# A layer norm, feed-forward and windowed attention kernel: both of its ends rearranged

## The edit

The three loads of the query, key and value weights move from ScalarE's queue into SyncE's, behind the first two groups of x, and the prologue's orders on TensorE, ScalarE and VectorE change: weight transposes stand elsewhere, ScalarE normalises group 1, the casts of the constants come later, and TensorE turns z before it folds the value weights. In slot -1 ScalarE writes the masks ahead of its copies of the queries. Slots 16 and 17 and the last quad of slot 15 are replaced by a written out epilogue on every engine. In it the last group's second layer runs in two halves of one sequence each: statistics, normalisation, turn, mix, the three products, the gating, the sum and a store for each half. The half's squares are ScalarE's and its differences and sums VectorE's; for group 14 the difference and the sum are VectorE's too. The statistics of the last group's first two tiles are laid beside the sums of the last quad. The helpers that the slots share with the epilogue are the same code, moved out (`factor`, `output`, `products`, `normalise`, `high`, `products_out`, `by_factor`, `low`, `output_sum`), and are left out here.

```diff
-LAST = GROUPS + 1
+LAST = GROUPS - 1
...
         def each_slot(slot):
 
             slot(-1, -1, (QUADS - 1,))
-            for s in range(LAST + 1):
+
+            for s in range(GROUPS - 1):
                 slot(s, s, range(QUADS))
+            slot(GROUPS - 1, GROUPS - 1, range(QUADS - 1))
...
         @block.sync
         def _(sp):
+            def weights_in(part):
+                c = slice(1024 * part, 1024 * part + 1024)
+                sp.dma_start(wqkv_st[:, c], w_qkv[:, c]).then_inc(s_wqkv[part], 16)
+
             sp.dma_start(x[:, 0:TILES, :], x_tiles[:, 0:TILES, :]).then_inc(s_load0, 16)
             sp.dma_start(cst[:, 0:128], consts[:, 0:128]).then_inc(s_ident, 16)
             sp.dma_start(ffn_st[:, 1, :], w_k).then_inc(s_ffn_weights, 16)
             sp.dma_start(ffn_st[:, 0, :], w_r).then_inc(s_ffn_weights, 16)
             sp.dma_start(ffn_st[:, 2, :], w_v).then_inc(s_ffn_weights, 16)
             sp.dma_start(x[:, TILES:2 * TILES, :], x_tiles[:, TILES:2 * TILES, :]).then_inc(s_load1, 16)
+            weights_in(0)
+            weights_in(1)
             sp.dma_start(cst[:, 128:], consts[:, 128:]).then_inc(s_const, 16)
+            weights_in(2)
             sp.dma_start(wout_st, w_out.rearrange("(j p) c -> p j c", p=128)).then_inc(s_wout, 16)
             sp.dma_start(x[:, 2 * TILES:, :], x_tiles[:, 2 * TILES:, :]).then_inc(s_loadrest, 16)
 
@@ -209,7 +227,14 @@
 
             slot(-2, -2, ())
             each_slot(slot)
-            sp.wait_ge(s_store, 16 * GROUPS)
+            rows = slice(TILES * (GROUPS - 2), TILES * (GROUPS - 1))
+            sp.wait_ge(s_x[1], GROUPS - 1)
+            sp.dma_start(out_tiles[:, rows, :], x[:, rows, :]).then_inc(s_store, 16)
+            for h in range(2):
+                rows = slice(TILES * (GROUPS - 1) + 2 * h, TILES * (GROUPS - 1) + 2 * h + 2)
+                sp.wait_ge(s_ex, h + 1)
+                sp.dma_start(out_tiles[:, rows, :], x[:, rows, :]).then_inc(s_store, 16)
+            sp.wait_ge(s_store, 16 * (GROUPS + 1))
...
+            def epilogue():
+                last, gg = QUADS * GROUPS - 1, GROUPS - 2
+
+                def turn_half(bank, h):
+                    pe.wait_ge(s_ey, h + 1)
+                    take(bank)
+                    for i in range(2):
+                        op = pe.transpose(ps[:, bank, 128 * i:128 * i + 128], y[0][:, 2 * h + i, :], ident)
+                    op.then_inc(s_eyTp, 1)
+                    holder[bank] = (s_eyT, h + 1)
+
+                def k_half(bank, h):
+                    pe.wait_ge(s_emix, 2 * h + 1)
+                    take(bank)
+                    mm(ps[:, bank, 0:SEQ], ffn_wT[:, 1, :], kact[0][:, half(h)], start=True, stop=True).then_inc(s_ekp, 1)
+                    holder[bank] = (s_erelu, h + 1)
+
+                def by_tile_half(bank, h, src, weights, done, freed):
+                    take(bank)
+                    for i in range(2):
+                        c = slice(SEQ * h + 128 * i, SEQ * h + 128 * i + 128)
+                        op = mm(ps[:, bank, 128 * i:128 * i + 128], src[:, c], weights, start=True, stop=True)
+                    op.then_inc(done, 1)
+                    holder[bank] = (freed, h + 1)
+
+                def r_half(bank, h):
+                    pe.wait_ge(s_emix, 2 * h + 2)
+                    by_tile_half(bank, h, xr[0], ffn_wT[:, 0, :], s_erp, s_eth)
+
+                def v_half(bank, h):
+                    pe.wait_ge(s_ekact, h + 1)
+                    by_tile_half(bank, h, kact[0], ffn_wT[:, 2, :], s_evp, s_egv)
+
+
+                holder[0] = holder[1] = (s_exp, 2 * last + 2)
+                factor(7, last)
+                turn(0, y[1], s_yTp[1], gg + 1, s_y[1], s_yT[1])
+                output(6, last - 1)
+                turn_half(1, 0)
+                products(last)
+                ffn_k(7, 1, gg)
+                ffn_r(0, 1, gg)
+                output(6, last)
+                k_half(1, 0)
+                r_half(2, 0)
+                ffn_v(3, 1, gg)
+                v_half(4, 0)
+                turn_half(5, 1)
+                k_half(7, 1)
+                r_half(0, 1)
+                v_half(1, 1)
...
             def prologue():
                 pe.wait_ge(s_ident, 16)
...
                 turn(6, y[0], s_yTp[0], 1, s_y[0], s_yT[0])
+                transposed_weights(0)
                 ffn_k(7, 0, 0)
                 ffn_r(6, 0, 0)
-                transposed_weights(0)
+                transposed_weights(1)
                 ffn_v(7, 0, 0)
-                transposed_weights(1)
-                transposed_weights(2)
                 pe.wait_ge(s_trc, 5)
                 folded_qk(0)
                 folded_qk(1)
                 turn(6, y[0], s_yTp[0], 2, s_y[0], s_yT[0])
+                transposed_weights(2)
+                turn(7, z, s_zTp, 1, s_z, s_zT)
                 pe.wait_ge(s_trc, 7)
                 pe.wait_ge(s_wout, 16)
                 folded_vo(0, (4, 5))
-                turn(7, z, s_zTp, 1, s_z, s_zT)
                 pe.wait_ge(s_zsplit, 1)
...
             prologue()
             each_slot(slot)
+            epilogue()
...
-            for part in range(3):
-                act.dma_start(wqkv_st[:, 1024 * part:1024 * part + 1024], w_qkv[:, 1024 * part:1024 * part + 1024]
-                              ).then_inc(s_wqkv[part], 16)
...
+            def epilogue():
+                last, gg = QUADS * GROUPS - 1, GROUPS - 2
+
+                def turned_half(bank, h):
+                    act.wait_ge(s_eyTp, h + 1)
+                    act.activation(yT[0][:, h, 1:], ps[:, bank, 0:SEQ], ACT.Copy).then_inc(s_eyT, 1)
+
+                def relu_half(bank, h):
+                    act.wait_ge(s_ekp, h + 1)
+                    act.activation(kact[0][:, half(h)], ps[:, bank, 0:SEQ], ACT.Relu).then_inc(s_erelu, 1)
+
+                def square_half(h):
+                    act.wait_ge(s_erelu, h + 1)
+                    act.activation(kact[0][:, half(h)], kact[0][:, half(h)], ACT.Square).then_inc(s_ekact, 1)
+
+                def tanh_half(bank, h):
+                    act.wait_ge(s_erp, h + 1)
+                    act.activation(tanh_r[0][:, half(h)], ps[:, bank, 0:SEQ], ACT.Tanh, scale=0.5).then_inc(s_eth, 1)
+
+                normalise(GROUPS, 1, y[1], gg, s_y[1])
+                turned(0, 1, gg)
+                high(last)
+                turned_half(1, 0)
+                products_out(last)
+                relu(7, 1, gg)
+                tanh(0, 1, gg)
+                relu_half(1, 0)
+                square_half(0)
+                tanh_half(2, 0)
+                turned_half(5, 1)
+                relu_half(7, 1)
+                square_half(1)
+                tanh_half(0, 1)
...
             def prologue():
...
                 scaled_weights(0)
-                relu(7, 0, 0)
                 scaled_weights(1)
-                tanh(6, 0, 0)
                 weights_out(0)
                 weights_out(1)
-                scaled_weights(2)
-                for b in range(2, 6):
-                    weights_out(b)
+                relu(7, 0, 0)
+                tanh(6, 0, 0)
+                weights_out(2)
+                weights_out(3)
+                act.wait_ge(s_norm1, 1)
+                for i in range(TILES):
+                    op = act.activation(y[0][:, i:i + 1, :], x[:, TILES + i:TILES + i + 1, :], ACT.Identity,
+                                        scale=nscale[:, TILES + i:TILES + i + 1], bias=nbias[:, TILES + i:TILES + i + 1])
+                op.then_inc(s_y[0], 1)
                 folded_out(0)
                 act.wait_ge(s_mix[0], 1)
                 turned(6, 0, 1)
+                scaled_weights(2)
                 folded_out(1)
+                weights_out(4)
+                weights_out(5)
                 turned_z(7, 0)
                 folded_vo_out(0, (4, 5))
...
                         for i in range(2):
                             act.wait_ge(s_shift, 2 * quad + 3 + i)
                             act.activation(P[(q + 1) % 2][:, i, :], S[:, i, :], ACT.Exp).then_inc(s_exp, 1)
+                    if s < 0:
+                        masks(q)
                     ahead, heads = heads_of(s, q)
                     for j, h in enumerate(heads):
                         query_out(2 + j, g + ahead, h)
...
+                    if s >= 0 and scored(s, q) and scored(s, q + 1):
+                        masks(q)
...
             prologue()
             each_slot(slot)
+            epilogue()
...
+            def last_statistics(h):
+
+                dve.wait_ge(s_outadd, TILES * (GROUPS - 1) + 2 * h + 2)
+                yield from link(moments(0, GROUPS - 1, (2 * h, 2 * h + 1)))
+                for i in (2 * h, 2 * h + 1):
+                    op = dve.bn_aggr(mean_var[:, i, :], stats[:, i, :])
+                yield from link(op)
+                yield from linked(scale_and_bias(2 * h, 2 * h + 2))
+
+            def epilogue():
```

(189 more changed lines are left out.)

11 lines of the change are left out of this document (6 added, 5 removed).

## The computation

```python
def mix(x, W_r, W_k, W_v, mu_r, mu_k):           # x: (32, 256, 128)
    x_prev = concatenate([zeros, x[:, :-1, :]], axis=1)
    xr = mu_r * x + (1 - mu_r) * x_prev
    xk = mu_k * x + (1 - mu_k) * x_prev
    return sigmoid(xr @ W_r.T) * (square(relu(xk @ W_k.T)) @ W_v.T)

def attn(x, gamma, W_qkv, W_gates, b_gates, W_out):
    xn = rms_norm(x, gamma)
    q, k, v = heads(xn @ W_qkv)                  # 16 heads of 64
    # blocks of 32 queries see their own block and the one before, 33 keys at most
    out = softmax(mask(q @ k.T / 8)) @ v
    out = out * sigmoid(xn @ W_gates + b_gates)
    return out @ W_out

x = x + 0.5 * mix(layernorm(x), ...)             # first feed-forward layer
x = x + attn(layernorm(x), ...)
x = x + 0.5 * mix(layernorm(x), ...)             # second, the same weights
```

## The kernel as it stood

| | |
|---|---|
| time, median of 3 | 891.49 us (889.33 to 894.25) |
| profiled execution | 891.55 us, span 889.7 us, granted clock 0.982 |
| TensorE matmul busy | 828.1 us (93%) |
| VectorE busy | 718.2 us (81%) |
| ScalarE busy | 608.6 us (68%) |
| GpSimd busy | 102.4 us (12%) |
| chain that ended last | PE 54%, DVE 31%, ACT 10% |
| TensorE busy in 0 to 20 us | 4.46 us |
| TensorE busy in 60 to 80 us | 15.73 us, granted clock 0.83 |
| TensorE busy in 865 to 875 us | 3.15 us, granted clock 0.78 |
| TensorE busy in 875 to 889.7 us | 6.47 us, granted clock 0.62 |

### One profiled run, no edit

The page is one execution under the profiler, slowest core; times in us unless marked ns, Lnnn a source line. Parts: engine busy times, 40 slices in busy tenths (PEclk is TensorE's granted clock), DMA queues, the critical chain, the costliest instruction groups (busy, mean ns, idle before and its releaser), DMA issues.

```text
span 889.7 us, 17185 instructions
## 1 busy us (share of the span) xinstructions
PE 828.1 (93%) x6557; PEld 593.6 (67%) x6557; DVE 718.2 (81%) x2090; ACT 608.6 (68%) x1164; POOL 102.4 (12%) x96
## 2 busy tenths in 40 slices
PE   3788999999999999999999999999999999998873
PEld 2555766677767766776677767776777767765552
DVE  4677888888879888888888888888987888878842
ACT  2565768777786868677786868768686876757431
POOL 0000010111111111011111111111111111010102
PEclk9998999999999999999999999999999999999986
DMA  9200000000000000000000000000000000000000
GB/s 257 75 24 1 1 25 1 25 13 24 9 28 2 13 25 13 25 13 25 1 13 25 13 25 13 24 14 24 2 13 25 13 24 14 24 14 1 13 1 24
DMA packets 19169, 20.28 MB, mean 23 GB/s; under 512 B 1936, under 2 KB 13200, under 8 KB 19088
## 3 DMA queue, kind: packets, MB, share of 16 engines
q1 hardware_dynamic: 17936, 17.59, 6.3%
q10 hardware_dynamic: 1152, 1.59, 0.6%
HBM read 6.86 MB, written 4.19 MB: 12 GB/s over the span
## 4 chain that ended last, share of the span: by engine, by line
PE 54%; DVE 31%; ACT 10%; issue 2%; DMA 1%; POOL 0%; SPq 0%; POOLq 0%; DVEq 0%
PE ps L446 13%; PE ps L397 10%; PE ps L420 5%; DVE P L887 4%; PE ps L242 4%; ACT P_hi L584 4%; DVE m_half L846 4%; ACT t L502 4%; PE ps L235 4%; PE ps L265 3%; PE ps L267 3%; PE ps L266 3%; DVE shift_rows L855 3%; DVE d_half L865 2%; PE ps L426 2%
## 5 line engine op out<-in xcount | busy, mean ns | idle before, releaser
L446 PEld LDWEIGHTS ps<-fold_vo,U 128*128 128x128 f32 x2048 | 241.2, 194 | 7.0 <-ACT U L612 3.8
L446 PE MATMUL ps<-fold_vo,U 128*128 128x128 f32 x2048 | 243.0, 278 | 2.4 <-ACT U L612 2.2
L584 ACT ACTIVATE P_hi<-P 128x1024 f16<-128x1024 f32 x64 | 67.7, 1058 | 171.8 <-DVE P L887 171.8
L502 ACT ACTIVATE t<-ps 128x512 f32<-128x512 f32 x256 | 145.0, 603 | 12.0 <-PE ps L267 3.4
L612 ACT ACTIVATE U<-ps 128x512 f32<-128x512 f32 x256 | 132.4, 617 | 15.3 <-PE ps L426 15.3
L846 DVE TRANSPOSE_TENSOR_REDUCE m_half<-ps 128x16 f32<-128x512 f32 x128 | 89.5, 710 | 55.4 <-PE ps L397 49.1
L397 PE MATMUL ps<-t,zT 128*32 128x512 f32 x1024 | 124.7, 605 | 2.8 <-ACT ps L605 2.8
L898 DVE TENSOR_TENSOR P_lo<-P,P_hi 128x1024 f16<-128x1024 f32 x64 | 78.0, 1219 | 39.6 <-ACT P_hi L584 39.6
L265 PE MATMUL ps<-zT_hi,fold_qk_lo 128*128 128x512 f32 x256 | 101.3, 396 | 1.9 <-DVE zT_lo L702 1.9
L267 PE MATMUL ps<-zT_hi,fold_qk_hi 128*128 128x512 f32 x256 | 100.9, 394 | 0.0
L266 PE MATMUL ps<-zT_lo,fold_qk_hi 128*128 128x512 f32 x256 | 100.4, 392 | 0.0
(11 more groups left out here) (98 smaller groups left out, 1203.5 us busy)
## 6 DMA issues: line engine op xcount, KB each, us to landing
z_own<-z_parts SPq DMA_DIRECT2D x16, 256.0 KB, 2.3
out_dram<-x SPq DMA_DIRECT2D x16, 256.0 KB, 2.3
z_prev<-z_parts SPq DMA_DIRECT2D x16, 192.0 KB, 2.5
t<-in_L_attn_W_qkv_dram ACTq DMA_DIRECT2D x3, 512.0 KB, 8.0
z_prev<-z_parts SPq DMA_DIRECT2D x16, 48.0 KB, 2.1
x<-in_L_attn_x_dram SPq DMA_DIRECT2D x2, 256.0 KB, 6.6
t<-in_L_attn_W_out_dram SPq DMA_DIRECT2D x1, 512.0 KB, 9.7
cst<-in_constants_dram SPq DMA_DIRECT2D x1, 280.0 KB, 10.1
```

Of the source, the lines that this page charges most:

```text
L446: op = mm(work(q, "out")[:, 0:128], U[:, h, :, :].rearrange("p b q -> p (b q)"), fold_vo[:, h, :], start=(h == 0), stop=(h == HEADS - 1))
L502: act.activation(t[gg % 2][:, h, :], ps[:, bank, :], ACT.Copy).then_inc(s_tev, 1)
L584: act.activation(P_hi[:, :, :], P[q % 2][:, :, :], ACT.Copy).then_inc(s_phi, 1)
```

## Measured

The edit saved 2.5% of the run time.

| | before | after |
|---|---|---|
| time, median | 891.86 us (889.33 to 894.25, 4 runs) | 870.24 us (868.41 to 870.4, 4 runs) |
| profiled execution, span | 891.55, 889.7 us | 870.4, 868.4 us |
| granted clock, mean of the span | 0.982 | 0.987 |
| TensorE matmul busy | 828.1 us (93%) | 825.6 us (95%) |
| VectorE busy | 718.2 us (81%) | 722.9 us (83%) |

The changed kernel takes 0.9753 of the time before (95% interval 0.9723 to 0.9783), 21.6 us less. The products are the same ones; what went is mostly waiting at both ends.

What follows compares the result with a forecast made beforehand. TensorE was taken to bound the long middle, an engine-to-engine chain both ends; 7.7 (start) + 2.4 (masks) + 11.1 (end) = 21.2 us from 891.5 gave 870.3 us, range 864 to 877.

Steps and rivals of the forecast that it cites:

- the middle keeps its length: Long middle: TensorE is busy 93% of the time and the change leaves its work alone, so its length should stay.
- The 93%: Long middle: the share of time TensorE was said to be busy there.
- The start: Path to the first scores: 4.0 us of VectorE idle time and 3.7 us before z's turn go, 7.7 us together.
- 4.0 us of VectorE waiting for the second group of x: Start: VectorE idle until 13.00 us for group 1 of x, sharing DMA engines with weights; all 4.0 us should go.
- 3.7 us in which z waited to be turned by TensorE: Start: z ready at 29.23 us, turned at 32.91 behind another turn and the folding; the whole 3.7 us taken away.
- nothing long stands between: Start, new order: nothing long between z being ready and its turn, so the whole 3.7 us wait was taken away.
- The masks: Slot -1: masks began at 64.04 instead of 61.59 behind ScalarE's query copies and scores waited; removing this gains 2.4 us.
- 2 us for the clock in either direction: Both ends: TensorE's clock, low there before, could add or take some 2 us.
- The end: Last attention sum to last second-layer sum: 22.1 us becomes 9.5, less 1.5 us of cost, gaining 11.1 us.
- 22.1 us down to 9.5: End: two layer passes shrink to group 15's second sequence, statistics about 3.2 us and the rest in halves about 6.3.
- the cost of 1.5 us for statistics and products put ahead of the last projection: End: other half's statistics beside the last quad's sums and group 14's products before the last projection cost about 1.5 us.

## Looking back

### Why the prediction was right in the total and wrong in two of its terms

The main cause: at both ends the kernel waited along one chain from engine to engine, and the change shortened both. It brought 21.6 us (891.86 to 870.24), against a forecast of 21.2. By marks in the two traces, two thirds are the end's: from the last quad's factor matmul to the end of the span 40.3 us became 26.3. With the written out epilogue alone the time was 878.79 us, with the new start alone 883.5, against 890.61.

**That the middle keeps its length** was right: its 771 us changed by 0.33 us, and with the new start alone the last quad still began 7.0 us earlier. The 93% that the forecast gave for the middle is TensorE's share of the whole span; from 80 to 845 us of the kernel before it was 98% (750.25 of 765 us).

**The start, forecast 7.7 us, brought 4.45 up to the first scores.** This is the first mis-sized term. It was made of 4.0 us of VectorE waiting for the second group of x, and 3.7 us in which z waited to be turned by TensorE. Both waits did go (3.99 us, and 3.68 down to 0.06). One load of 64 KB, issued at 2.7 us in either kernel, tells why the first did; in the list of DMA issues (last column: us from issue to landing, for x the median of two loads, of which the later one is the second group's) of the kernel before, and then of the kernel after:

```profile
x<-in_L_attn_x_dram SPq DMA_DIRECT2D x2, 256.0 KB, 6.6
...
t<-in_L_ffn_W_v_dram SPq DMA_DIRECT2D x1, 64.0 KB, 8.1
```

```profile
x<-in_L_attn_x_dram SPq DMA_DIRECT2D x2, 256.0 KB, 3.7
...
t<-in_L_ffn_W_v_dram SPq DMA_DIRECT2D x1, 64.0 KB, 3.3
```

With three 512 KB loads active on the other queue it took 8.1 us, without them 3.3. The Trainium skill, "DMA: Bandwidth & Descriptors", section "Queues, rings and completion order", says that each DMA engine takes turns between the queues that have work for it; by that rule these numbers agree. With the three loads alone put back the time was 874.2 us, 4.0 more by the medians and 2.5 by the spans of the profiled executions, so on the time this wait was worth 2.5 to 4 us of the 4.0 forecast.

The step that failed is the one that lets both gains reach the first scores in full, since nothing long stands between. Ahead of the turn of z nothing long stood any more, and z was turned 6.75 us earlier than before (32.91 to 26.16), yet the first query matmul began only 5.33 us earlier (35.90 to 30.57), the feed-forward matmul behind three heads 4.38 (38.42 to 34.04), the first scores 4.45. In the timeline of the kernel before:

```profile
35.90 0.50 PE L265 MATMUL ps<-zT_hi,fold_qk_lo 128*128 128x512 f32 x1 [1.88 <-DVE zT_lo L702]
...
38.42 1.13 PE L235 MATMUL ps<-xk,ffn_wT 128*128 128x512 f32 x2 [0.19 <-DVE xk L686]
```

In that of the changed kernel the second of them is

```profile
34.04 1.02 PE L260 MATMUL ps<-xk,ffn_wT 128*128 128x512 f32 x2
```

The chain that ended last, in the changed kernel (start, us, what):

```profile
24.99 1.12 DVE z L929 x4
...
26.16 1.12 PE ps L253 x4
27.28 2.04 PE ps L307 x16
29.34 1.09 ACT fold_vo L603 x2
30.43 0.14 issue
30.57 0.77 PE ps L290
```

The folding of the value weights, which had stood ahead of the turn of z, now stands behind it, and the first head writes the PSUM bank that ScalarE must first copy the fold out of. This cost 1.42 us (6.75 - 5.33). A reordering had moved the 3 us of fold and copy behind the turn, and not off the path. With the fold in two other banks the first head came 1.35 us sooner behind the first cast of the turned z, and the kernel took 868.89 us. The second loss is TensorE's clock: it was granted 0.66 in 30 to 35 us, and from the first query matmul to the feed-forward matmul behind three heads 3.47 us passed (34.04 - 30.57) instead of 2.52 (38.42 - 35.90). The third lies ahead of z and is 0.83 us on VectorE, told below.

**The masks, forecast 2.4 us, brought 2.24** between the first scores and the second. Behind them came 1.0 us that no term had: in the kernel before, the second scores took 3.53 us and the granted clock was 0.67 from 65 to 75 us, in the changed one 1.92 us and 0.75 to 1.00 from 65 on. The forecast had set aside 2 us for the clock in either direction. With the masks alone put back the time was 873.79 us, 3.55 above the changed kernel. 2.24 us of that lay between the first scores and the second. The second scores were slow again there (3.46 us), but by the third that had cost only 0.23 us, and the clock was 1.00 from 65 to 75 us. So the other 0.76 us of the 1.0 are not the masks': the kernel before had the half clock twice in this stretch, in the second scores and in the query matmuls behind them (0.68 in 70 to 75 us), each of the other two only once. What set off the second time stays open. TensorE did not mostly wait in 60 to 80 us of the kernel before: it was busy for 15.73 of the 20 us, in part at the low clock.

**The end, forecast 11.1 us, brought 13.9.** This is the second mis-sized term, and only one piece of it is off. From the last attention sum to the last sum of the layer the forecast took 22.1 us down to 9.5; measured were 22.06 and 9.89. What was left behind the last sum was one layer on half of the last group, instead of the rest of group 14's layer and then a whole layer on the last group. With the first half moved back behind the last sum it was 12.8 us, and the kernel took 873.56 us. Having one half ahead is thus worth 3 us, and the remaining 9 belong to taking group 14's layer off the path and to the shorter steps; these two were not told apart. The step that failed is the cost of 1.5 us for statistics and products put ahead of the last projection. The statistics delayed the last quad's factor matmul by 0.3 us (TensorE waited 3.20 us ahead of it, and 2.90 with the first half moved back); the marks count this to the middle. From that matmul to the last projection 0.3 us more passed than before (10.04 instead of 9.72). The products in front of the projection cost nothing: TensorE had to wait for ScalarE's 2.1 us of copies there anyway. Something was won instead. The last projection, 32 matmuls, took 5.47 us before and 3.84 after, and the table by stretches shows the clock, for the kernel before and then for the changed one (the granted clock is the third figure from the end):

```profile
855.00:865.00 10.00, 7.42 (x62) 6.12 (x59) 2.58 (x7) 2.66 (x5) 1.04 (x1) 0.83 0.00 0
```

```profile
850.00:860.00 10.00, 7.93 (x60) 7.02 (x60) 3.83 (x21) 4.10 (x9) 1.04 (x1) 1.00 0.01 2
```

Before, TensorE stood idle for 2.17 us ahead of that projection and the clock fell in the stretch; with the two products in the gap 0.22 us of idle time were left and the clock stayed at its upper level. In all six kernels that have the products there the projection took 3.84 us, also with the first half moved back; with the new start alone, which leaves them out, it took 5.47 behind a wait of 2.17. No run moved the products alone. So the term was +1.3 us instead of -1.5. From the last sum to the end of the span 2.24 us passed instead of 2.72, 0.5 us more that no term had; the last store had become 128 KB instead of 256, and no run tells whether that is the reason.

**In sum**, the start brought 3.25 us less than forecast and the masks 0.16 less, the end 2.85 us more, and the stretch from the second scores to the last quad 0.66 more (0.99 - 0.33). The errors cancelled: that the forecast of 870.3 us met 870.24 so closely is luck.

### What to carry to other kernels

When an order is changed so that a critical step comes sooner, look at what now stands behind it, and at which buffer the next critical step takes: a wait that leaves its place may come back one step later. At a drained end, count the layers and the width of what must follow the last result; work of other groups put into TensorE's waits cost nothing there, and with it the clock stayed up. And a lead that stood at the head of the long steady stretch (7.0 us with the new start alone) was still there at its end, while a forecast is tested by its terms and not by its total.

### What the runs showed of the hardware

A VectorE instruction of 0.16 us was stretched to 0.99 while GpSimd worked, and one of 0.18 to 0.39. In the timeline of the changed kernel:

```profile
22.13 1.04 POOL L1137 TENSOR_TENSOR xk<-yT 128x512 f32<-128x512 f32 x1 [21.68 <-ACT yT L559]
22.19 0.99 DVE L807 TENSOR_TENSOR rt<-nscale 128x4 f32<-128x4 f32 x1
...
60.89 1.04 POOL L1142 TENSOR_TENSOR kact<-kact 128x512 f32<-128x512 f32 x1 [11.24 <-ACT kact L564]
...
61.57 0.39 DVE L1062 TENSOR_TENSOR m_parts<-m_half 128x16 fp32r<-128x16 f32 x1
```

The first ended at 23.18, the second at 61.96, each within 0.03 us of the end of the GpSimd instruction beside it (23.17, 61.93). Four-element arithmetic took 0.99 us and held z back by 0.83 us, since group 1's difference on GpSimd had moved beside the statistics of group 0. In the run with the fold in other banks the same instruction took 0.99 us again. An instruction of VectorE that reads PSUM kept its length: the maxima over the scores took 0.72 us from 95.94 on, beside a GpSimd instruction from 95.38 to 96.42, and 0.72 too at 67.10 in the kernel before, where GpSimd was idle. The Trainium skill, "SBUF — State Buffer", section "SBUF: two separate sides", says that VectorE and GpSimd share one pair of ports, and that an instruction of VectorE with two inputs in SBUF must wait until an instruction of GpSimd that reads SBUF and began first has ended. By that rule the trace agrees: both stretched instructions have two such inputs.

TensorE's granted clock had one of two levels in these traces, the upper one (1.00) and the half (0.50 throughout 60 to 65 us in the run with other banks); figures between them are means of a stretch that has both. The half level came where TensorE had waited shortly before, but not every wait brought it: in the kernel before the first query matmul ran at the upper level (0.50 us) behind a wait of 1.88 us, in the changed kernel at the half (0.77 us) behind 1.28. In the first 20 us the figure does not tell the speed: it reads 1.00 in both kernels, while the pair of 512 column feed-forward matmuls took 2.08 us before and 1.92 after, and 1.02 at 34 us.

In the run with other banks the lead of 3.4 us over the changed kernel at the second scores was 2.2 at the third and 2.1 at the last quad: what is won ahead of a stretch at the half clock is not all kept, while the long middle took nothing more away.
